# Experts of a routed feed-forward layer: the inner width of 176 divided as 112 + 64 instead of 88 + 88, five matmuls for the down product

**Trace summary.** The page is one execution under the profiler, slowest core; times in us unless marked ns, Lnnn a source line. Parts: engine busy times, 40 slices in busy tenths (PEclk is TensorE's granted clock), DMA queues, the critical chain, the costliest instruction groups (busy, mean ns, idle before and its releaser), DMA issues. The chain is left out here.

```text
span 1135.2 us, 20108 instructions
## 1 busy us (share of the span) xinstructions
PE 986.0 (87%) x5908; PEld 836.1 (74%) x5908; DVE 747.4 (66%) x2207; ACT 594.5 (52%) x1341; POOL 556.5 (49%) x491
## 2 busy tenths in 40 slices
PE   5378999999999999999999997699999999999600
PEld 4256788787887778887777876578999999999500
DVE  3557688777788687788687664576555555555365
ACT  3355555645556464565455442376555555555313
POOL 0023322635545364454454546546676667666522
PEclk8679899999999998999899988899999999999855
DMA  5010180211111211111012238746776777777494
GB/s 184 5 44 5 46 290 13 76 48 38 49 34 41 84 40 43 34 45 44 33 51 77 86 87 269 200 82 109 120 123 115 122 117 122 118 118 120 59 391 201
DMA packets 84433, 110.25 MB, mean 97 GB/s; under 512 B 12074, under 2 KB 70378, under 8 KB 84202
## 3 DMA queue, kind: packets, MB, share of 16 engines
q0 software_dynamic: 26832, 36.13, 19.2%
q1 hardware_dynamic: 56345, 68.65, 18.9%
q10 hardware_dynamic: 1152, 4.19, 0.9%
HBM read 53.08 MB, written 55.59 MB: 96 GB/s over the span
## 5 line engine op out<-in xcount | busy, mean ns | idle before, releaser
L1487 POOL DMA_INDIRECT sums<-yo,y_row x143 | 223.4, 1562 | 118.1 <-DMA sums<-yo,y_row 47.4
L1500 PE MATMUL bank<-we,xT 128*128 x858 | 179.6, 344 | 4.1 <-ACT xT L1558 3.2
L667 POOL DMA_INDIRECT x_rows<-x,sloti x128 | 138.3, 1080 | 36.5 <-issue 29.6
L1500 PEld LDWEIGHTS bank<-we,xT 128*128 128x128 f32 x858 | 135.8, 189 | 21.5 <-issue 5.1
L1619 DVE TENSOR_TENSOR hbe<-gse,bank 128x176 f32<-128x176 f32 x143 | 48.2, 337 | 139.1 <-ACT gse L1569 139.1
L1500 PE MATMUL bank<-we,hTe 88*128 x858 | 135.6, 293 | 0.0
L708 PE MATMUL bank<-x1T,sup 128*128 128x256 f32 x704 | 123.9, 299 | 3.3 <-DVE hf L1213 3.3
L949 ACT ACTIVATE gs<-bank 128x256 f32<-128x256 f32 x80 | 30.6, 382 | 154.9 <-PE bank L710 154.6
L698 POOL TENSOR_TENSOR rstd<-vare,half 128x1 f32<-128x1 f32 x32 | 17.9, 559 | 190.9 <-DVE vare L1334 190.9
L1500 PEld LDWEIGHTS bank<-we,hTe 88*128 88x128 f32 x858 | 110.5, 189 | 0.2
L708 PEld LDWEIGHTS bank<-x1T,sup 128*128 128x128 f32 x704 | 100.9, 193 | 10.8 <-DVE hf L1213 5.2
(11 more groups left out here) (216 smaller groups left out, 2195.8 us busy)
## 6 DMA issues: line engine op xcount, KB each, us to landing
xr<-x_rows SPq DMA_DIRECT2D x143, 132.5 KB, 2.5
ys<-sums SPq DMA_DIRECT2D x24, 512.0 KB, 10.5
sums<-padrow SPq DMA_DIRECT2D x2, 4096.0 KB, 15.8
raw_e<-in_up SPq DMA_DIRECT2D x16, 352.0 KB
uTb<-in_uT SPq DMA_DIRECT2D x8, 512.0 KB, 4.1
ut<-in_u SPq DMA_DIRECT2D x32, 128.0 KB, 2.0
sums<-acc SPq DMA_DIRECT2D x32, 128.0 KB, 1.7
out_dram<-res_c ACTq DMA_DIRECT2D x8, 512.0 KB, 3.3
```

Of the source, the lines that this page charges most:

```text
L667: pool.indirect_dma_start(kept.x_rows, bass.IndirectOffsetOnAxis(ap=sloti[:, m % SLOTS, j:j + 1].bitcast(U32), axis=0), x1[:, m % SLOTS], ...
L1487: pool.indirect_dma_start(kept.sums[t % TABLES], bass.IndirectOffsetOnAxis(ap=y_row[:, r:r + 1].bitcast(U32), axis=0), yo[:, t % YO], None ...
L1500: return pe.matmul(out, x[:, a, j * P:(j + 1) * P], we[0:rows].rearrange("p a e n -> p (a e n)")[:, bass.ds(at_col + ((1 - b) * NE * W + j ...
```

**Starting point.**

| what | value |
|---|---|
| median of 3 runs | 1134.29 us (1132.26 to 1139.46) |
| the profiled execution | 1137.28 us, span 1135.2 us |
| TensorE busy over the span (PE) | 986.0 us, 87% |
| VectorE, ScalarE, GpSimd busy | 747.4, 594.5, 556.5 us |
| 800 to 900 us: PE, PEld, DVE, ACT, POOL busy | 100.00, 93.94, 53.76, 58.65, 68.30 us |
| 800 to 900 us: granted clock, DMA share | 1.00, 0.72 |
| 700 to 800 us: PE, DVE busy, granted clock | 83.98, 63.84 us, 0.93 |

**Task.**

```python
def _silu_and_mul(gu):
    g, u = jnp.split(gu, 2, axis=-1)
    return jax.nn.silu(g) * u

# x: 4096 tokens x 256; 16 experts, inner width I = 176, four experts per token; Is = 704
shared = _silu_and_mul(x @ shared_gate_up_w.T) @ shared_down_w.T
shared = shared * jax.nn.sigmoid(x @ sgate_w.T)
routing_weights = jax.nn.softmax(x @ gate_w.T, axis=-1)
topk_w, topk_ids = jax.lax.top_k(routing_weights, 4)

def body(acc, ew):
    w13_e, w2_e, e = ew                       # 352 x 256, 256 x 176
    coef = jnp.sum(jnp.where(topk_ids == e, topk_w, 0.0), axis=-1)
    h = _silu_and_mul(x @ w13_e.T)
    acc = acc + (h @ w2_e.T) * coef[:, None]
    return (acc, None)
out = shared + sparse_out

# the layer: x = layernorm(x + mamba2(x)); x = layernorm(x + ffn(x))
```

**Change tried.** The inner width of 176 is divided as 112 + 64. The first 112 rows keep their three terms. The 64 that are left are transposed from a block of 128 columns that holds them twice (hb is now 240 wide), so the second half of hT holds their high parts in partitions 0 to 63 and, after a subtraction in place, their low parts in 64 to 127. One matmul of 128 rows, against the high weights laid down twice, gives high x high and low x high at once; with high x low the down product has five matmuls. VectorE writes hb with two instructions in place of one, and the low part of the hidden with two in place of one. The weights of an expert come in five transfers instead of two, the down weights now fill 128 partitions. In the first stage the last nine experts are loaded as before up to the third; the other six come behind the store of sum NC-4 = 28.

```diff
--- before.py
+++ after.py
@@ -52,6 +52,8 @@
 TOPK = 4
 FI = 176
 HF = FI // 2
+FA = 112
+FB = FI - FA
 NSL = 704 // FI
 REGION = NC * P + P
 TILES = NC * TOPK + NE - 1
@@ -622,12 +624,15 @@
                     store_sum(n - 5)
             sp.wait_ge(y_made, NC)
             sp.wait_ge(z_made, NC)
-            for e in range(NE):
-                if e not in sum(EARLY, ()):
-                    weights.load(sp, e)
+            late = [e for e in range(NE) if e not in sum(EARLY, ())]
+            for e in late[:3]:
+                weights.load(sp, e)
             store_sum(NC - 5)
             plan.pads(sp)
-            for m in range(NC - 4, NC):
+            store_sum(NC - 4)
+            for e in late[3:]:
+                weights.load(sp, e)
+            for m in range(NC - 3, NC):
                 store_sum(m)
 
         def gpsimd(pool):
@@ -1389,7 +1394,7 @@
             return we[:, 1, e, 0:UP], we[:, 0, e, 0:UP], raw[e][:, 0:UP]
 
         def split2(e):
-            return we[0:HF, 1, e, UP:W], we[0:HF, 0, e, UP:W], raw[e][0:HF, UP:W]
+            return we[:, 1, e, UP:W], we[:, 0, e, UP:W], raw[e][:, UP:W]
 
         xr = sb("xr", [P, RING, XW])
         pair = sb("pair", [P, RING, TOPK])
@@ -1397,8 +1402,9 @@
         y_row = sb("y_row", [P, RING], I32)
         xT = sb("xT", [P, 2, 2, KD * P], F32R)
         gs = sb("gse", [P, 2, FI])
-        hb = sb("hbe", [P, 2, FI])
-        hT = sb("hTe", [HF, 2, 2, 2 * P], F32R)
+        hb = sb("hbe", [P, 2, FI + FB])
+        hT = sb("hTe", [P, 2, 2 * P], F32R)
+        hTl = sb("hTl", [P, 2, P], F32R)
         yo = sb("yo", [P, YO, DM])
 
         raw_in = [sem(f"raw_in{e}") for e in range(NE)]
@@ -1439,10 +1445,13 @@
 
         def load(sp, e):
             sp.dma_start(raw[e][:, 0:UP], up[:, e].rearrange("p k n -> p (k n)")).then_inc(raw_in[e], 16)
-            sp.dma_start(raw[e][0:HF, UP:W], down[:, e].rearrange("p k n -> p (k n)")).then_inc(raw_in[e], 16)
+            sp.dma_start(raw[e][0:HF, UP:UP + DM], down[:, e, 0]).then_inc(raw_in[e], 16)
+            sp.dma_start(raw[e][HF:P, UP:UP + DM], down[0:P - HF, e, 1]).then_inc(raw_in[e], 16)
+            for h in range(2):
+                sp.dma_start(raw[e][h * FB:(h + 1) * FB, UP + DM:W], down[FA - HF:HF, e, 1]).then_inc(raw_in[e], 16)
 
         def split_hi(act, e):
-            act.wait_ge(raw_in[e], 32)
+            act.wait_ge(raw_in[e], 80)
             for (hi, _, whole), ready in ((split13(e), hi13_ready), (split2(e), hi2_ready)):
                 act.copy(hi, whole).then_inc(ready, 1)
 
@@ -1494,17 +1503,31 @@
             pe.wait_ge(kept.place_ready, 1)
             pe.wait_ge(table_ready, 3)
 
-            def product(out, x, rows, at_col, width, lo_ready, t):
+            def columns(at_col, rows, lo, offset, width):
+
+                return we[0:rows].rearrange("p a e n -> p (a e n)")[:, bass.ds(at_col + ((1 - lo) * NE * W + offset), width)]
+
+            def rows_product(out, x, at_col, t):
 
                 def term(j, a, b, **flags):
-                    return pe.matmul(out, x[:, a, j * P:(j + 1) * P], we[0:rows].rearrange("p a e n -> p (a e n)")[:, bass.ds(at_col + ((1 - b) * NE * W + j * width), width)], **flags)
+                    return pe.matmul(out, x[:, a, j * P:(j + 1) * P], columns(at_col, P, b, j * 2 * FI, 2 * FI), **flags)
 
                 for j in range(2):
                     term(j, 0, 0, start=j == 0, stop=False)
                     term(j, 0, 1, start=False, stop=False)
-                pe.wait_ge(lo_ready, t + 1)
+                pe.wait_ge(xlo_ready, t + 1)
                 term(0, 1, 0, start=False, stop=False)
                 return term(1, 1, 0, start=False, stop=True)
+
+            def hidden_product(out, h, lo, at_col, t):
+
+                first, second = at_col + UP, at_col + UP + DM
+                pe.matmul(out, h[0:FA, 0:P], columns(first, FA, 0, 0, DM), start=True, stop=False)
+                pe.matmul(out, h[0:FA, 0:P], columns(first, FA, 1, 0, DM), start=False, stop=False)
+                pe.matmul(out, h[0:FB, P:2 * P], columns(second, FB, 1, 0, DM), start=False, stop=False)
+                pe.wait_ge(hlo_ready, t + 1)
+                pe.matmul(out, lo[0:FA], columns(first, FA, 0, 0, DM), start=False, stop=False)
+                return pe.matmul(out, h[:, P:2 * P], columns(second, P, 0, 0, DM), start=False, stop=True)
 
             def turn_rows(t, k):
 
@@ -1518,13 +1541,13 @@
                 pe.wait_ge(xhi_ready, t + 1)
                 if t < NE:
                     pe.wait_ge(lo13_ready, t + 1)
-                product(pU[k % 2][:, 0:2 * FI], xT[:, k % 2], P, column, 2 * FI, xlo_ready, t).then_inc(u_made, 1)
+                rows_product(pU[k % 2][:, 0:2 * FI], xT[:, k % 2], column, t).then_inc(u_made, 1)
 
             def turn_hidden(t, k):
 
                 pe.wait_ge(h_ready, t + 1)
                 for j in range(2):
-                    mm = pe.transpose(pH[k % 2][0:HF, j * P:(j + 1) * P], hb[:, k % 2, j * HF:(j + 1) * HF], kept.ident[:])
+                    mm = pe.transpose(pH[k % 2][:, j * P:(j + 1) * P], hb[:, k % 2, j * FA:j * FA + P], kept.ident[:])
                 mm.then_inc(hT_made, 1)
 
             def go_down(t, k, column, first=False):
@@ -1533,7 +1556,7 @@
                     pe.wait_ge(lo2_ready, t + 1)
                 if not first:
                     pe.wait_ge(yo_ready, t - 1)
-                product(pO[k % 2][:, 0:DM], hT[:, k % 2], HF, column + UP, DM, hlo_ready, t).then_inc(d_made, 1)
+                hidden_product(pO[k % 2][:, 0:DM], hT[:, k % 2], hTl[:, k % 2], column, t).then_inc(d_made, 1)
 
             turn_rows(0, 0)
             at = {}
@@ -1561,7 +1584,7 @@
                 act.wait_ge(hT_made, t + 1)
                 if not first:
                     act.wait_ge(d_made, t - 1)
-                act.copy(hT[:, k % 2, 0], pH[k % 2][0:HF, 0:2 * P]).then_inc(hhi_ready, 1)
+                act.copy(hT[:, k % 2], pH[k % 2][:, 0:2 * P]).then_inc(hhi_ready, 1)
 
             def gate(t, k):
 
@@ -1600,7 +1623,9 @@
 
             def lo_hidden(t, k):
                 dve.wait_ge(hhi_ready, t + 1)
-                dve.tensor_tensor(hT[:, k % 2, 1], pH[k % 2][0:HF, 0:2 * P], hT[:, k % 2, 0], ALU.subtract).then_inc(hlo_ready, 1)
+                dve.tensor_tensor(hTl[:, k % 2], pH[k % 2][:, 0:P], hT[:, k % 2, 0:P], ALU.subtract)
+                dve.tensor_tensor(hT[FB:P, k % 2, P:2 * P], pH[k % 2][FB:P, P:2 * P], hT[FB:P, k % 2, P:2 * P],
+                                  ALU.subtract).then_inc(hlo_ready, 1)
 
             def pick(t, k):
 
@@ -1616,7 +1641,8 @@
             def hide(t, k):
 
                 dve.wait_ge(gs_ready, t + 1)
-                dve.tensor_tensor(hb[:, k % 2], gs[:, k % 2], pU[k % 2][:, FI:2 * FI], ALU.mult).then_inc(h_ready, 1)
+                dve.tensor_tensor(hb[:, k % 2, 0:FI], gs[:, k % 2], pU[k % 2][:, FI:2 * FI], ALU.mult)
+                dve.tensor_tensor(hb[:, k % 2, FI:FI + FB], gs[:, k % 2, FA:FI], pU[k % 2][:, FI + FA:2 * FI], ALU.mult).then_inc(h_ready, 1)
 
             for e in range(2, AHEAD):
                 split_lo(dve, e)
```

**Predicted.** The prediction took TensorE to bound the steady expert tiles before, with VectorE's chain of waits close behind and the limit after. It summed 1134.3 + 7 (steady tiles) + 2 (weight splitting) + 7 (later start) to about 1150 us, range 1132 to 1164.

**Outcome.** The kernel now needs 3.5% more time.

The changed kernel takes 1173.36 us (median of 4 runs, 1172.72 to 1179.5) against 1134.93 us before (median of 4): 38.4 us more, a ratio of 1.0346 with a 95% interval of 1.0298 to 1.0395. The span of its profiled execution is 1172.0 us.

The account below looks back on a forecast made before the run.

Parts of the forecast that it names:

- The kernel before is bound by TensorE: Steady expert tiles: TensorE never idles at 2.26 us; one down matmul less leaves 2.12, 20 us less over 143 tiles.
- VectorE's ring: Expert stage, gate through VectorE's low parts to the next gate: 2.10 us before, about 2.34 after, then setting the pace.
- The two added instructions: VectorE, expert tiles: the extra hidden write and the split low part together lengthen the chain of waits by 0.24 us.
- The sum for the steady tiles: Expert stage: 0.08 us more per tile, less any overestimate, over about 125 steady tiles gives +5 to +10 us.
- 2 to 3 were forecast: Expert tiles where weights are still split: VectorE is busier, +2 to +3 us.
- The experts start 6 to 10 us later: Start of the expert stage: thirty weight loads between two stores of sums, 12 us to issue, delay the last addition.
- The way to the other side: Expert tiles: added instructions cost only 0.1 us together and late loads hide; 2.20 us per tile, about 9 us gained, 1126 us.

**Why the prediction was wrong.**

The direction was right; the time was forecast as 1150 us in a range of 1132 to 1164 and came out at 1173.4. The main cause of the slowdown: the new instruction that makes the low part of the last 64 hidden rows works on partitions 64 to 127. It and the one behind it on VectorE start only when their predecessor has finished, 0.09 and 0.13 us later than on partitions 0 to 63, and they lie in the ring that sets the tile's pace (a ring: the chain of waits from one tile's gate, the activation of the up product on ScalarE, through the engines to the next tile's gate). With that instruction on partitions 0 to 63, in a kernel whose down matmuls all had 112 or 128 rows, the time was 1146.8 us; on 64 to 127 it was 1170.8 us writing to a tile of its own. Their ratios to the kernel before are 1.0123 and 1.0345, and 1.0362 when it wrote in place on 64 to 127. So 24.0 us, where the whole change cost 38.4. Most of the rest is the start of the expert stage, 12.8 us later. There is a second cause under the first: the down matmul on 64 rows stalls TensorE. With the hidden's low part taken out of the ring and the stalls left in, a tile took 2.39 us, against 2.26 before and 2.46 in the changed kernel. No run mended the partitions alone; by these tiles that would give back about 0.07 us a tile, some 10 us, as an estimate.

The forecast missed by 23 us. The ring made the tile 2.46 us and not 2.34, which over 143 tiles is 17 us, and the experts' start moved by 12.8 us where 7 were put in.

- **"The kernel before is bound by TensorE; one matmul less leaves 2.12 us a tile." This step failed.** TensorE counted as busy 100.00 of 100 us, but the ends of matmuls are modelled, and its weight loads stood idle 0.10 us a tile ahead of the up product (11.1 us in 115 tiles). With one of the six down matmuls left out of the kernel before, and nothing else changed, the tile stayed at 2.26 us and the time at 1131.1 against 1131.8 us (ratio 0.997, 0.9939 to 1.0001). The tile was set by a ring: gate on ScalarE, high copy of the hidden, high copy of the next rows, their release to TensorE, the six up matmuls, the next gate. The five-matmul trace shows it closed, 0.85 + 0.14 + 1.26 = 2.25 us. So the change had nothing to gain in the steady tiles, where 20 us were taken for it as the most. The forecast time did not suffer from it, as the 2.26 us that it started from were measured.
- **"VectorE's ring lies close behind, at 2.10 us, and the change makes it the limit." Right, though not at the size forecast.** In the changed kernel it closes without a gap at 2.46 us: 0.35 from gate to hide, 1.43 from there to the end of the low rows, 0.06 to release TensorE, 0.62 for the last two up matmuls. With the low rows made first, which takes the hidden's low part out of the ring, the tile fell to 2.39 us, and the stage was 10.6 us shorter in the trace. The time was 1164.1 us, by its interval not clear of the changed kernel's. A ring of 2.34 us, as forecast, would by this run not have set the pace: TensorE with its stalls needs 2.39.
- **"The two added instructions lengthen the ring by 0.24 us." This term was mis-sized: it measured 0.38 to 0.40.** The instructions by themselves cost less than I took: put into the kernel before, they lengthened the way from hide to the low rows' end by 0.17 us, the tile stayed at 2.26 us and the time where it was (ratio 0.9997). The other 0.22 us come from the partitions. Behind an instruction on partitions 0 to 127 one on 64 to 127 began 0.29 to 0.30 us after its predecessor, and the next, back on 0 to 127, 0.32 to 0.33 us after it; on partitions 0 to 63 both were 0.20. I had looked at columns only. The Trainium skill has this as a rule, in "VectorE: DVE Perf Modes", section "Two Vector instructions with no wait between them": an instruction whose inputs or output start in another group of 32 partitions than the last ones from the same memory is held, and a held one "starts only when every earlier Vector instruction has finished". By that rule both the instruction on 64 to 127 and its successor are held and the one on 0 to 63 isn't; the traces agree, with 0.30 and 0.32 against 0.20 us.
- **The sum for the steady tiles, 5 to 10 us, became 29 us** (143 x 0.20), out of 33.1 us that the expert stage grew. The remaining 4 us lie in the first tiles, where VectorE and ScalarE also split weights; 2 to 3 were forecast. In these tiles TensorE's granted clock was also lower than before, 0.50 against 0.89 from 740 to 750 us, after TensorE had been busy 1.20 us of the 10 us in front, against 4.76. What each of the two took is not separated.
- **What the prediction did not see: the 64-row matmul stalls TensorE.** Weight loads around it were 0.32 us apart, the others 0.11, so 0.42 us a tile, four times what the removed matmul saved. Taken alone it cost nothing here, since VectorE's ring was longer: with all down matmuls on 112 or 128 rows the gaps vanished, TensorE waited 0.43 us for ScalarE and VectorE instead, and the tile stayed at 2.46 us. It does show once the ring is shorter: with the low rows first the tile stood at 2.39 us, with no gap in TensorE's weight loads but these. The Trainium skill, "TensorEngine Tiling (Array Packing)", section "Key Properties", says that a change of tiling mode drains TensorE; the section "Available Configurations" lists tiles of 64 rows apart from those of 128. That fits the two gaps, one into the 64-row matmul and one out of it; that the 64-row matmul ran in that mode is not something the trace names.
- **"The experts start 6 to 10 us later": the mechanism right, the size short.** Thirty weight transfers between two stores of sums held VectorE's last addition back; it waited 14.96 us for one store. They took 15.7 us to issue, not 12, and the store behind them landed only 6.9 us after its issue. The start moved by 12.8 us. With the loads moved back ahead of the stores it came 5.9 us earlier, by the trace; the other 6.9 us are put down to the 45 transfers that are issued where 18 were, as what is left, which no run shows by itself. On the whole time that run's 1170.0 us can't be told from the changed kernel.
- **Tile and start account for nearly the whole:** with the low part on partitions 0 to 63 and no matmul on 64 rows the kernel is 15.0 us slower than before, and in that trace the experts start 13.0 us later after the last residual. Its tile was 2.26 us again, with TensorE waiting 0.21 us ahead of the up product, as with five matmuls in the kernel before. The granted clock was 1.00 from 800 to 1000 us in all of these runs, so the steady tiles owe nothing to the clock.

The way to the other side that was named, 1126 us if the ring took only 2.20 us, was closed anyway by ScalarE's ring at 2.25, and by the stalls, which hold the tile at 2.39.

**What to carry to other kernels.**

An engine whose busy share is full is not yet the limit: walk each ring of producer and consumer from tile to tile and add it up; the ring that comes to the period is the one that counts, and a second one a few hundredths behind it takes all that the first could give. When an instruction is split in two so that partitions can be packed, ask in which partitions each piece starts: here VectorE overlapped neighbours that started alike and not those that started at 0 and 64, and TensorE's weight loads came further apart into and out of a matmul on 64 rows. If a part of 64 rows is to be packed, put the piece that must start at partition 64 outside the ring, and keep its matmuls off 64 rows; the first alone left the tile at 2.39 us, the second alone at 2.46. And when two limits lie close together, a run that removes one of them shows only the distance to the other.

**What the runs showed of the hardware.**

- Two VectorE instructions of 128 columns on partitions that start alike begin 0.20 us apart at 0.28 us each, also when the first has 128 partitions and the second 64; with a start at 64 behind a start at 0 it is 0.30, and back again 0.32.
- Writing a result over its own input cost nothing: 0.20 us between starts in place on partitions 0 to 63.
- Down matmuls of 256 columns on 88, 112 or 128 rows follow each other at 0.11 to 0.12 us, and 112 after 128 rows costs nothing; into a matmul on 64 rows and out of it the weight loads were 0.32 us apart.
- A matmul can be taken out of a stream in which TensorE shows as busy throughout, and nothing is gained: the wait before the up product went from 0.10 us a tile (11.1 us in 115 tiles) to 0.20.
